# Attention scores with the keys on partitions instead of the queries

**Profile.** How to read it: one execution, slowest core, us unless ns; L and a number is a source line. 1 busy time by engine, 2 the same in 40 slices (tenths; PEclk the granted TensorE clock), 3 DMA queues, 4 the chain that set the end, 5 groups by cost and what they waited for, 6 DMA issues and landing times.

```text
span 2020.1 us, 33215 instructions
## 1 busy us (share of the span) xinstructions
PE 1991.4 (99%) x12948; PEld 1802.9 (89%) x12948; DVE 1019.3 (50%) x1652; ACT 876.6 (43%) x1597; POOL 322.2 (16%) x104
## 2 busy tenths in 40 slices
PE   7999999999999999999999999999999999999988
PEld 6899999998989999999999998999999999998765
DVE  2145455546464555545554646455544555464445
ACT  4444444444444454435443444435443444344332
POOL 3201010020202020202102020202020101102442
PEclk9999999999999999999999999999999999999978
DMA  4601001010101010102301010101010100103300
GB/s 162 209 21 42 20 13 48 8 53 0 61 0 61 0 61 0 51 26 93 142 12 51 0 61 0 61 0 61 0 41 20 41 20 10 63 1 111 119 31 18
DMA packets 17008, 90.45 MB, mean 45 GB/s; under 512 B 2426, under 2 KB 2426, under 8 KB 14404
## 3 DMA queue, kind: packets, MB, share of 16 engines
q1 hardware_dynamic: 16964, 89.83, 12.9%
HBM read 81.56 MB, written 8.26 MB: 44 GB/s over the span
## 4 chain that ended last, share of the span: by engine, by line
PE 94%; DMA 2%; DVE 2%; POOL 1%; ACT 1%; issue 0%; POOLq 0%; DVEq 0%; ACTq 0%
PE banks L819 25%; PE banks L820 24%; PE banks L821 24%; PE banks L917 8%; PE banks L901 8%; PE banks L916 4%; DMA stage<-wq 1%; POOL cx_lo L363 1%; POOL wv_lo L363 0%; DVE v_lo L660 0%; PE banks L919 0%; ACT v_hi L422 0%; ACT cx_hi L422 0%; DMA stage<-ctx 0%; POOL wk_lo L363 0%
## 5 line engine op out<-in xcount | busy, mean ns | idle before, releaser
L363 POOL TENSOR_TENSOR cx_lo<-stage,cx_hi 128x1000 fp32r<-128x1000 f32 (+2 forms) x73 | 263.1, 3616 | 1506.8 <-ACT cx_hi L422 1506.8
L820 PE MATMUL banks<-wv_lo,cx_hi 128*125 128x256 f32 x1536 | 432.2, 281 | 0.0
L821 PE MATMUL banks<-wv_hi,cx_lo 128*125 128x256 f32 x1536 | 431.2, 281 | 0.0
L819 PE MATMUL banks<-wv_hi,cx_hi 128*125 128x256 f32 x1536 | 430.5, 280 | 0.3 <-DVE v_lo L617 0.3
L819 PE MATMUL banks<-cx_hi,wk_hi 128*128 128x250 f32 (+2 forms) x1088 | 372.6, 342 | 0.1
L821 PE MATMUL banks<-cx_hi,wk_lo 128*128 128x250 f32 (+2 forms) x1088 | 367.5, 338 | 0.0
L820 PE MATMUL banks<-cx_lo,wk_hi 128*128 128x250 f32 (+2 forms) x1088 | 366.2, 337 | 0.0
L617 DVE TENSOR_TENSOR v_lo<-banks,v_hi 125x256 fp32r<-125x256 f32 x384 | 162.7, 424 | 359.0 <-ACT v_hi L427 358.8
L472 ACT ACTIVATE p_sb<-banks,negmax 112x1500 f32<-112x1500 f32 x128 | 194.0, 1516 | 224.7 <-DVE negmax L680 224.7
L819 PEld LDWEIGHTS banks<-wv_hi,cx_hi 128*125 128x125 f32 x1536 | 285.4, 186 | 1.1 <-DVE v_lo L617 0.5
L427 ACT ACTIVATE v_hi<-banks 125x256 fp32r<-125x256 f32 x384 | 146.9, 383 | 321.3 <-PE banks L821 318.1
(11 more groups left out here) (128 smaller groups left out, 2617.0 us busy)
## 6 DMA issues: line engine op xcount, KB each, us to landing
stage<-ctx SPq DMA_DIRECT2D x32, 1000.0 KB
stage<-ctx SPq DMA_DIRECT2D x32, 500.0 KB
stage<-wq SPq DMA_DIRECT2D x8, 1024.0 KB
stage<-wo SPq DMA_DIRECT2D x8, 1024.0 KB
q_dram<-qo SPq DMA_DIRECT2D x4, 896.0 KB, 7.2
o_dram<-qo SPq DMA_DIRECT2D x4, 896.0 KB, 3.8
qo<-q_dram SPq DMA_DIRECT2D x4, 896.0 KB, 4.4
qo<-o_dram SPq DMA_DIRECT2D x4, 896.0 KB, 5.7
```

The costliest lines, as they stand in the source:

```text
L363: nc.gpsimd.tensor_tensor(lo, stage[0:rows, slot, 0:width], hi.bitcast(F32), ALU.subtract).then_inc(split_done, 1)
L819: nc.tensor.matmul(dst, ah, bh, start=first, stop=False)
L820: nc.tensor.matmul(dst, ah, bl, start=False, stop=False)
L821: return nc.tensor.matmul(dst, al, bh, start=False, stop=last)
```

**Starting point.**

| | before |
|---|---|
| time, median of 3 runs | 2013.27 us (2012.89 to 2021.0) |
| span of the profiled execution | 2020.1 us |
| PE busy | 1991.4 us, 99% |
| weight loads busy | 1802.9 us, 89% |
| DVE busy | 1019.3 us, 50% |
| ACT busy | 876.6 us, 43% |
| POOL busy | 322.2 us, 16% |
| mean granted clock of TensorE, share of full | 0.989 |

**Task.**

```python
k = (key @ wk).reshape(b, tk, HKV, D)
v = (value @ wv).reshape(b, tk, HKV, D)
k = jnp.repeat(k, REP, axis=2)
v = jnp.repeat(v, REP, axis=2)
q = q * (1.0 / jnp.sqrt(jnp.asarray(D, q.dtype)))
scores = jnp.einsum('bqhd,bkhd->bhqk', q, k)
probs = jax.nn.softmax(scores, axis=-1)
out = jnp.einsum('bhqk,bkhd->bqhd', probs, v).reshape(b, tq, HQ * D)
return out @ wo
...
x = x + jnp.tanh(g_xattn[0]) * _L0_xattn_ref(_layernorm(x, axis=-1), ctx_4096, ...)
x = x + jnp.tanh(g_ffn[0]) * _L0_ffn_ref(_layernorm(x, axis=-1), ...)
```

**Change tried.** Keys are now the stationary side of the scores: each of 12 chunks of 125 keys gives a tile of 125 keys by 224 query rows, two chunks to a bank, so that the probabilities lie as the weighing needs them. The maximum and the sum of a query row then run over the chunks, by strided reductions on VectorE, and over the partitions, by a transpose, a reduction, and a transpose back of the value spread over 128 columns. VectorE subtracts the maximum and ScalarE takes the exponential, in six parts; the high part comes from ScalarE, the remainder from GpSimd. The output is multiplied by the inverse sum after the weighing. The weighing of a step now stands behind the scores of the next step, in three pieces with the transposes of the maximum between them, and the last one within the output projection.

```diff
-        pt = sb("pt", [128, NPT * CPB * 4 * ROWS], F32R)
-        otmp = sb("otmp", [128, 2 * ROWS])
+        pt = sb("pt", [128, 2 * NCH * RW], F32R)
+        otmp = sb("otmp", [128, RW])
+        best = sb("best", [128, 2 * RW])
+        row_max = sb("row_max", [128, RW])
+        row_acc = sb("row_acc", [128, RW])
+        max_wide = sb("max_wide", [128, 2, 128])
+        inv_wide = sb("inv_wide", [128, 2, 128])
+        minus_max = sb("minus_max", [128, RW])
...
+            def p_lo(step, first=False):
+
+                if not first:
+                    pool.wait_ge(pv_full, step)
+                for j in range(SB):
+                    pool.wait_ge(p_hi_ready, step * SB + (j + 1))
+                    nc.gpsimd.tensor_tensor(ptlj[0:CH, j, :], p3[0:CH, j, :], pthj[0:CH, j, :].bitcast(F32),
+                                            ALU.subtract).then_inc(p_ready, 1)
+
+            def chain(step, first=False):
+                p_lo(step, first)
+
             def body(it, g, b, then):
+                step = it * PAIRS
+                chain(step + 1)
+                chain(step + 2)
                 if then == NEXT_BATCH:
                     for q in range(QUARTERS):
                         ctx_lo(b * QUARTERS + (L_LOOP[g] + q), q % 2, q)
@@ -389,9 +421,16 @@
                     for q in range(QUARTERS):
                         ctx_lo(L_SWITCH + 1 + q, (1 + q) % 2, q)
                     lo_part(L_SWITCH + 5, 1, W4, wv_hi[:, :], wv_lo[:, :])
-
+                else:
+                    lo_part(L_WO, 0, W4, wo_hi[0], wo_lo[0])
+                    lo_part(L_WO + 1, 1, W4, wo_hi[1], wo_lo[1])
+                chain(step + 3)
+                if then != LAST:
+                    chain(step + 4)
...
-            def exp_half(step, h):
-
-                act.wait_ge(max_ready, step * 2 + h + 1)
-                nc.scalar.activation(ph[0:ROWS, h, :].rearrange("p (t n) -> p t n", t=THIRDS),
-                                     banks[0:ROWS, 3 * h:3 * h + 3, 0:T3], ACT.Exp, bias=negmax[0:ROWS, h:h + 1],
-                                     accum_out=row_sum[0:ROWS, h:h + 1]).then_inc(exp_ready, 1)
-
-            def transposed(step):
-                for h, j in TR:
-                    act.wait_ge(tr_full, step * len(TR) + (h * NPT + j + 1))
-                    nc.scalar.activation(
-                        pt6[0:CH, j, :, 0, h, :],
-                        banks[0:CH, 3 * h + j, 0:CPB * ROWS].rearrange("p (c r) -> p c r", c=CPB),
-                        copy).then_inc(tr_hi, 1)
...
+            def spread(step):
+
+                act.wait_ge(max_spread, step + 1)
+                nc.scalar.activation(minus_max[:, :], banks[:, 6, 256:256 + RW], copy).then_inc(minus_max_ready, 1)
+
+            def pv_take(step):
+
+                act.wait_ge(pv_full, step + 1)
+                nc.scalar.activation(otmp[:, :], banks[:, 7, 0:RW], copy).then_inc(pv_copied, 1)
+
+            def exp_part(step, j):
+                act.wait_ge(shifted, step * SB + (j + 1))
+                nc.scalar.activation(p3[0:CH, j, :], p3[0:CH, j, :], ACT.Exp).then_inc(exp_ready, 1)
+
+            def p_hi(step, j, first=False):
+                act.wait_ge(exp_ready, step * SB + (j + 1))
+                if j == 0 and not first:
+                    act.wait_ge(pv_full, step)
+                nc.scalar.activation(pthj[0:CH, j, :], p3[0:CH, j, :], copy).then_inc(p_hi_ready, 1)
+
+            def chain(step, g_next, b_next, p_next, first=False, keys=True):
+
+                if keys:
+                    split_q(g_next, b_next, p_next)
+                spread(step)
+                if not first:
+                    pv_take(step - 1)
+                exp_part(step, 0)
+                exp_part(step, 1)
+                if keys:
+                    k_take(step + 1, 0)
+                p_hi(step, 0, first)
+                exp_part(step, 2)
+                p_hi(step, 1, first)
+                exp_part(step, 3)
+                p_hi(step, 2, first)
+                if keys:
+                    k_take(step + 1, 1)
+                exp_part(step, 4)
+                p_hi(step, 3, first)
+                exp_part(step, 5)
+                if keys:
+                    k_take(step + 1, 2)
+                p_hi(step, 4, first)
+                p_hi(step, 5, first)
+                if keys:
+                    k_take(step + 1, 3)
...
+            def maxima(step):
+
+                for i, (lo, n) in enumerate(((0, 4), (4, 2))):
+                    dve.wait_ge(score_full, step * SB + (lo + n))
+                    nc.vector.tensor_reduce(best[0:CH, i * RW:(i + 1) * RW],
+                                            banks[0:CH, lo:lo + n, 0:2 * RW].rearrange("p j (s r) -> p r j s", s=2),
+                                            AX.XY, ALU.max).then_inc(best_step, 1)
+                dve.wait_ge(best_step, step * 2 + 2)
+                nc.vector.tensor_tensor(row_max[0:CH, :], best[0:CH, 0:RW], best[0:CH, RW:2 * RW],
+                                        ALU.max).then_inc(max_ready, 1)
+
+            def sums(step):
+
+                dve.wait_ge(exp_ready, step * SB + SB)
+                nc.vector.tensor_reduce(row_acc[0:CH, :],
+                                        p_sb[0:CH, 0:NCH * RW].rearrange("p (c r) -> p r c", c=NCH),
+                                        AX.X, ALU.add).then_inc(sum_ready, 1)
+
+            def reduce_max(step):
+
+                dve.wait_ge(max_turned, step + 1)
+                nc.vector.tensor_reduce(negmax[0:ROWS, :], banks[0:ROWS, 6, 0:256].rearrange("p (h k) -> p h k", h=2),
+                                        AX.X, ALU.max, negate=True).then_inc(max_reduced, 1)
+                dve.wait_ge(max_reduced, step + 1)
+                nc.vector.tensor_copy(max_wide[0:ROWS, :, :],
+                                      negmax[0:ROWS, :].unsqueeze(2).to_broadcast([ROWS, 2, 128])).then_inc(max_wide_ready, 1)
+
+            def shift(step, j, first=False):
+                if j == 0:
+                    dve.wait_ge(minus_max_ready, step + 1)
+                    if not first:
+                        dve.wait_ge(p_ready, step * SB)
+                nc.vector.tensor_tensor(p3[0:CH, j, :].rearrange("p (s r) -> p s r", s=2),
+                                        banks[0:CH, j, 0:2 * RW].rearrange("p (s r) -> p s r", s=2),
+                                        minus_max[0:CH, :].unsqueeze(1).to_broadcast([CH, 2, RW]),
+                                        ALU.add).then_inc(shifted, 1)
+
+            def reduce_sum(step):
+
+                dve.wait_ge(pv_copied, step + 1)
+                nc.vector.tensor_reduce(row_sum[0:ROWS, :], banks[0:ROWS, 7, 256:512].rearrange("p (h k) -> p h k", h=2),
+                                        AX.X, ALU.add).then_inc(sum_reduced, 1)
+                dve.wait_ge(sum_reduced, step + 1)
+                nc.vector.reciprocal(rinv[0:ROWS, :], row_sum[0:ROWS, :]).then_inc(recip_ready, 1)
+                dve.wait_ge(recip_ready, step + 1)
+                nc.vector.tensor_copy(inv_wide[0:ROWS, :, :],
+                                      rinv[0:ROWS, :].unsqueeze(2).to_broadcast([ROWS, 2, 128])).then_inc(inv_wide_ready, 1)
+
+            def scale_out(step, p, b):
                 nc.vector.tensor_tensor(qo3[:, p * REP:(p + 1) * REP, bass.ts(b, TQ)],
-                                        ring[bank][:, 0:2 * ROWS].rearrange("p (h t) -> p h t", h=REP),
+                                        banks[:, 6, 256:256 + RW].rearrange("p (h t) -> p h t", h=REP),
                                         otmp[:, :].rearrange("p (h t) -> p h t", h=REP),
-                                        ALU.add).then_inc(use_done, 1)
-
-            def max_half(step, h):
-                dve.wait_ge(score_full, step * 2 + h + 1)
-                nc.vector.tensor_reduce(negmax[0:ROWS, h:h + 1], banks[0:ROWS, 3 * h:3 * h + 3, 0:T3], AX.XY,
-                                        ALU.max, negate=True).then_inc(max_ready, 1)
-
-            def normalise(step, h):
-                n = step * 2 + h + 1
-                dve.wait_ge(exp_ready, n)
-                nc.vector.reciprocal(rinv[0:ROWS, h:h + 1], row_sum[0:ROWS, h:h + 1]).then_inc(recip_ready, 1)
-                dve.wait_ge(recip_ready, n)
-                nc.vector.tensor_scalar(ph[0:ROWS, h, :], ph[0:ROWS, h, :], rinv[0:ROWS, h:h + 1], None,
-                                        ALU.mult).then_inc(prob_ready, 1)
-
-            def transposed(step):
-                for h, j in TR:
-                    dve.wait_ge(tr_hi, step * len(TR) + (h * NPT + j + 1))
-                    nc.vector.tensor_tensor(
-                        pt6[0:CH, j, :, 1, h, :],
-                        banks[0:CH, 3 * h + j, 0:CPB * ROWS].rearrange("p (c r) -> p c r", c=CPB),
-                        pt6[0:CH, j, :, 0, h, :].bitcast(F32), ALU.subtract).then_inc(tr_done, 1)
...
```

(303 more changed lines are left out.)

194 lines of the change are left out of this document (69 added, 125 removed).

**Estimate beforehand.** TensorE was taken to bound the attention loop; some 2.5 us saved in each of 16 batches, 40 us, less about 10 us for the uncovered first softmax and jitter, gave 1985 us, 8 times in 10 between 1945 and 2040 us.

**After the run.** Run time went up by 12.6%.

| | before | after |
|---|---|---|
| time, median of 4 runs each | 2014.35 us (2012.89 to 2021.0) | 2270.02 us (2267.2 to 2278.32) |
| span of the profiled execution | 2020.1 us | 2276.5 us |
| PE busy | 1991.4 us, 99% | 2004.3 us, 88% |
| DVE busy | 1019.3 us, 50% | 1367.3 us, 60% |
| ACT busy | 876.6 us, 43% | 873.0 us, 38% |

The ratio is 1.1263, with a 95% interval of 1.123 to 1.1297: the change makes the kernel 12.6% slower, where 1985 us was forecast. TensorE was idle for 28.7 us of the span before (2020.1 - 1991.4) and is for 272.2 us after.

What follows compares the result with a forecast made beforehand.

Steps and rivals of the forecast that it cites:

- TensorE loses about 100 us of work: TensorE in the attention loop: net about 1.6 us less a step over 64 steps, 100 us in all, if it never waits.
- the eight small transposes and the other terms: TensorE per step: small transposes add 1.2 us; removed transposes save 2.77 us, scores 0.2 us; weighing stays about the same.
- The maxima take 2.05 and 1.05 us, the six shifts 3.3 us: VectorE per step: maxima at 1.72 us for 1500 elements; shifts sized like the six subtractions of the kernel before.
- The sums take 3.0 us: VectorE per step: row sums over 2688 elements take 3.0 us, priced at 1.72 us for 1500 elements.
- the strided reductions as its risk: Rival: strided reductions or longer hand-overs add 1.5 us per step to TensorE's wait, about 2065 us; chance of slower 0.25.
- The maximum is about 2 us late in the two steps that follow a key stage directly, and those take 18.9 us: Two steps of each four: the maximum's first transposes come about 2 us late, so these steps stay near 18.9 us.
- The steps behind a values stage have time to spare and take 17.2 us: The two steps of each four behind a values stage: they fall to about 17.2 us.
- Values stages stay as they were: Values stages between attention steps: the prediction gives no change in their time; its saving per batch comes from the steps.

**Why the prediction was wrong.**

The main cause of the slowdown is that VectorE gives the maximum too late. TensorE waits 183.1 us for it, and behind the long waits its clock falls. The larger part is the row sums: in two steps of each batch TensorE waits 3.84 us, because the row sums of the step before, 5.05 us, stand ahead of the maximum on VectorE. With the sums cut to one chunk of twelve the kernel took 2079.55 us instead of 2270.02, 190 us less. The smaller part is GpSimd's work on the context remainders, which holds VectorE up: with that cut to 8 columns alone it took 75 us less. With both cut it took 1984.19 us, 1.6% less than the kernel before (ratio 0.9838).

- **TensorE loses about 100 us of work (no transposes of the probabilities, scores of 224 columns).** Right in kind and nearly in size: with both hold-ups taken out TensorE was busy 92 us less than before, and most steps took 17.6 us where 17.2 was forecast and 18.7 was the time before. The forecast for the eight small transposes and the other terms was about 0.4 us short, of which 0.3 us is a wait for the maximum in nearly every step.
- **The maxima take 2.05 and 1.05 us, the six shifts 3.3 us.** Right: they took 2.02, 1.08 and, for all six, 3.45 us. The distance of 224 elements cost nothing here with PSUM as the source: 2.02 us for 1792 elements is 1.13 ns each, and the maximum over 1500 neighbouring ones before, 1.72 us, is 1.15 ns each.
- **The sums take 3.0 us.** This is the step that failed first. They took 5.05 us, because the rate of a reduction out of PSUM was used for elements 896 bytes apart in SBUF. Over neighbouring elements the same reduction took 2.94 us, and the kernel 114 us less. The forecast had named the strided reductions as its risk, at 1.5 us a step and 2065 us; it was 2.1 us on this one instruction.
- **The maximum is about 2 us late in the two steps that follow a key stage directly, and those take 18.9 us.** The place was right, the wait was 3.84 us, and with the sums at 2.94 us it was 1.76 us, close to the forecast. But most of those steps then still took 20.7 us, not 18.9, since nothing was allowed for the clock: behind 23 of the 31 waits of 1.76 us it fell (to a mean of 0.51 over 3.5 us in the one read). Behind the other 8 it did not, and there the step took 19.1 us, close to the forecast. With TensorE kept busy in the wait of 3.84 us the clock stayed up and the time fell by 51 us (31 such steps, 1.6 us each). Where the clock fell, the wait of 1.76 us thus cost 3.1 us of step time (20.7 against 17.6 us).
- **The steps behind a values stage have time to spare and take 17.2 us.** Wrong for one in nearly every batch, which mostly took 22.8 to 24.8 us, 23.1 us in the middle: the last operation of the maximum (row_max), or the copy that spreads it, took 3.9 to 4.6 us instead of 0.4 or less, beside GpSimd's subtraction of 2000 columns, and the clock fell behind TensorE's wait of 4.1 to 4.6 us for row_max as well. With these subtractions cut to 8 columns the steps took 17.6 us and the kernel 75 us less. The forecast added up VectorE's work by itself and did not ask which instructions GpSimd could block.
- **Values stages stay as they were.** Most took 18.3 us instead of 17.05, because the sums also held back the value remainders by 1.1 us. With shorter sums that was gone.

The profiled spans add up to this. TensorE's idle time rose by 243.5 us and its busy time by 13 us, 256.4 in all; the 13 us are 92 us of removed work against 105 us of slower matmuls (2004.3 against 1899.3 us for the same matmuls at a mean clock of 0.99, with both hold-ups taken out). The size of the sums alone does not explain the miss: with them at 2.94 us, about as forecast, the kernel still took 2155.84 us. The order of VectorE's work is a part of it as well: with the sums ahead of the last key remainder the changed kernel took 2168.18 us. Whether a better order and neighbouring sums together would bring the changed kernel under the one before was not tried.

**What to carry to other kernels.**

When work moves off a saturated engine onto one that was half idle, what counts is the latest result that the saturated engine waits for, not the other's busy share: list what stands ahead of that result in its queue, and price each instruction by its source (SBUF or PSUM), the distance of its elements, and who else uses SBUF at that time. A wait of TensorE of a few microseconds can cost more than itself, because the matmuls behind it may run at half clock; here each of 31 waits of 3.84 us cost about 1.6 us more. An operation with two SBUF inputs on the path to a critical result should not be able to meet a long GpSimd operation.

**What the runs showed of the hardware.**

- A VectorE reduction of 125x2688 float32 out of SBUF took 5.05 us with the elements 896 bytes apart and 2.94 us with neighbouring ones. Out of PSUM at the same distance the same number of elements took 3.01 us in two instructions.
- A VectorE operation on two SBUF tiles of 224 columns took 0.39 us, and up to 4.6 us while GpSimd subtracted tiles of 2000 columns in SBUF. So did a copy from SBUF to SBUF of 0.29 us, which took 4.20 us.
- Behind each of 31 waits of 3.84 us TensorE's matmuls were slow for a few microseconds (granted clock 0.55 over 3.6 us in the one read); with matmuls without use in that wait it was 1.00. Shorter waits did it too, but not each time: behind 23 of 31 waits of 1.76 us the matmuls were slow (0.51 over 3.5 us in one, 1.00 in one of the other 8), and in another order of the same work behind 6 of 31 waits of 1.52 to 1.72 us. In the kernel before, without such waits, the granted clock was 1.00 through the attention loop.
